# Joining the scan of one batch to the next in a recurrent mixing stage, with interleaved query stages and a closing norm prepared earlier

**Trace summary.** One profiled execution on the slowest core, in us unless ns is written; L12 is line 12 of the kernel. 1 busy time (PEld: TensorE's weight loads), 2 busy tenths in 40 slices (PEclk: granted clock), 3 DMA queues, 4 the chain that ended last, 5 costly groups with the idle time before them and its releaser, 6 DMA issues. The chain is left out here.

```text
span 5035.1 us, 74797 instructions
## 1 busy us (share of the span) xinstructions
PE 4376.1 (87%) x27888; PEld 2763.1 (55%) x27888; DVE 3002.3 (60%) x4464; ACT 2387.2 (47%) x3710; POOL 2012.6 (40%) x1783
## 2 busy tenths in 40 slices
PE   8997799978997799968998899999997488798977
PEld 7886444426886444427886677777776233333332
DVE  2113477734554477734542788888885557666672
ACT  2112377752222377752223788888885122323222
POOL 1112477764443477764434100000002356656562
PEclk9998799999998799989999899999998688898988
DMA  5442333312321433322322211111011210010101
GB/s 209 161 155 103 115 92 100 101 60 83 99 86 68 120 93 96 95 76 71 101 84 97 77 28 49 32 53 32 26 30 60 86 42 34 26 67 26 59 34 50
DMA packets 213693, 387.09 MB, mean 77 GB/s; under 512 B 34720, under 2 KB 78624, under 8 KB 205888
## 3 DMA queue, kind: packets, MB, share of 16 engines
q1 hardware_dynamic: 213312, 381.88, 23.6%
HBM read 278.99 MB, written 102.76 MB: 76 GB/s over the span
## 5 line engine op out<-in xcount | busy, mean ns | idle before, releaser
L730 DVE CUSTOM_DVE_ANT_0 at_unused<-at_score,at_mask 128x1024 f32<-128x1024 f32 x512 | 607.0, 1215 | 294.9 <-PE at_score L556 237.7
L711 ACT ACTIVATE at_probs_t<-at_flat,at_key_bias 128x512 f32<-128x512 f32 x1024 | 649.2, 685 | 266.9 <-PE at_flat L574 256.2
L642 POOL TENSOR_TENSOR at_pair<-at_probs_t 128x512 f32<-128x512 f32 x512 | 642.0, 1287 | 163.1 <-ACT at_probs_t L711 152.5
L1037 DVE CUSTOM_DVE_ANT_0 at_probs<-at_score,at_mask 128x1024 f32<-128x1024 f32 x512 | 617.5, 1220 | 106.4 <-PE at_score L888 80.5
L903 PE MATMUL at_half<-at_ident,at_probs 128*128 128x128 f32 x4096 | 566.3, 282 | 59.2 <-issue 44.1
L996 ACT ACTIVATE at_probs<-at_probs,at_low 128x1024 f32<-128x1024 f32 x512 | 594.4, 1161 | 0.2 <-DVE at_low L1037 0.2
L903 PEld LDWEIGHTS at_half<-at_ident,at_probs 128*128 128x128 f32 x4096 | 450.4, 143 | 186.6 <-DVE at_probs_t L1027 93.8
L574 PE MATMUL at_flat<-at_q_st,at_k_st 128*128 128x512 f32 x1024 | 422.9, 454 | 31.6 <-ACT at_probs_t L711 18.0
L2214 POOL TENSOR_TENSOR mix_y<-mix_r_t,mix_state 128x512 f32<-128x512 f32 x256 | 328.6, 1288 | 252.9 <-DVE mix_state L2375 195.0
L992 ACT COPY at_probs_t<-at_half 128x512 f32<-128x512 f32 x608 | 348.5, 590 | 161.8 <-PE at_half L903 153.6
L981 POOL COPY at_v<-at_v_all 128x128 f32<-128x128 f32 x32 | 9.4, 296 | 970.6 <-PE at_head_out L918 970.6
(11 more groups left out here) (268 smaller groups left out, 8474.0 us busy)
## 6 DMA issues: line engine op xcount, KB each, us to landing
at_k_st<-spill_k SPq DMA_DIRECT2D x384, 128.0 KB, 2.6
at_q_st<-spill_q SPq DMA_DIRECT2D x576, 64.0 KB, 2.3
ff_w_fc<-in_w_fc SPq DMA_DIRECT2D x128, 256.0 KB, 2.7
ff_w_pr<-in_w_pr SPq DMA_DIRECT2D x128, 256.0 KB, 2.9
mix_w_big<-in_m_big SPq DMA_DIRECT2D x31, 1024.0 KB, 4.8
spill_k<-kv_k_hi SPq DMA_DIRECT2D x72, 256.0 KB, 2.0
spill_k<-kv_k_lo SPq DMA_DIRECT2D x72, 256.0 KB, 2.3
spill_v<-kv_v_st SPq DMA_DIRECT2D x72, 256.0 KB, 2.0
```

Of the source, the lines that this page charges most:

```text
L642: last = pool.tensor_tensor(pair[(4 * n + kp) % 3][:, j, :], probs_t[2 * kp % 4][:, j, :], probs_t[(2 * kp + 1) % 4][:, j, :], ALU.add)
L711: act.activation(probs_t[k % 4][:, j, :], flat[j % 2][:, :], ACT.Exp, bias=key_bias[:, col:col + 1], scale=-1.0).then_inc(s_exp, 1)
L730: dve.tensor_tensor_reduce(out=unused[t % 2][:, :], in0=buffer(n, t)[:, :], in1=mask[b % 2][:, :], scale=1.0, scalar=3.0e38, op0=ALU.add, ...
L1037: dve.tensor_tensor_reduce(out=probs[t % RING][:, :], in0=score[:, t % 2, :], in1=mask[b % 2][:, t // HPG, :], scale=1.0, scalar=3.0e38, o ...
```

**Starting point.**

| what | value |
|---|---|
| median of 3 runs | 5040.48 us (5037.9 to 5046.06) |
| profiled execution: its own time, its span | 5037.15 us, 5035.1 us |
| TensorE (PE) busy | 4376.1 us, 87% |
| VectorE (DVE) busy | 3002.3 us, 60% |
| ScalarE (ACT) busy | 2387.2 us, 47% |
| GpSimd (POOL) busy | 2012.6 us, 40% |
| mean granted TensorE clock | 0.925 of full |

**Task.**

```python
# third layer, after the attention
out = out @ Wo + bo
x = out + hidden_state
mu = jnp.mean(x, axis=-1, keepdims=True)
var = jnp.var(x, axis=-1, keepdims=True)
return (x - mu) * jax.lax.rsqrt(var + EPS) * gamma + beta

# fourth layer: time mixing
xa = _ln(x, ln1_w, ln1_b)
sx = jnp.concatenate([state[:, 1:2] - xa[:, :1], xa[:, :-1] - xa[:, 1:]], axis=1)
xxx = jnp.tanh((xa + sx * maa_x) @ maa_w1).reshape(b, l, 5, DM)
xxx = jnp.einsum('blfd,fde->blfe', xxx, maa_w2)
xm = xa[:, :, None] + sx[:, :, None] * (maa_stack + xxx)
xk, xw, xv, xr, xg = (xm[:, :, j] for j in range(5))
w = jnp.exp(-jnp.exp(time_decay + jnp.tanh(xw @ td_w1) @ td_w2))
r, k, v, g = xr @ Wr.T, xk @ Wk.T, xv @ Wv.T, silu(xg @ Wg.T)
def step(s, rkvw):                       # scanned over the 512 tokens
    a = k_t[..., :, None] * v_t[..., None, :]
    out = jnp.einsum('bhi,bhij->bhj', r_t, u * a + s)
    return (a + w_t[..., :, None] * s, out)
x1 = x + groupnorm(out) * g @ Wo.T
# then a second norm, a token shift and three more 512x512 products (Wfk, Wfr, Wfv)
```

**Change tried.** In `time_mix` the loops over batches are joined. The spreads, outer products, gathers, high and low parts and finishes of slot 0 of a batch are issued at their place in the stream of slots, and no longer after the side work that remains at a batch's end. Three of the four receptance quarters of a batch move beside the batch's own scan, and the front of the next batch starts at slot 0. `queries` interleaves the turns of a batch with the projections of the batch before, by halves. `attend_shared` takes over the split of the output weights, the split of batch 0's attention output and the addition of the output bias, on GpSimd; `out_norm` keeps those in buffers held across both, and its normalisation moves from VectorE to ScalarE, which writes into PSUM.

```diff
 # queries
+            for b in range(B):
                 for g in range(4):
...
+                    project(b, g)
+                    if b + 1 < B and g < 2:
+                        turn(b + 1, 2 * g)
+                        turn(b + 1, 2 * g + 1)
...
             for b in range(B):
-                take_q(b)
                 if b + 2 < B:
                     layer_norm(b + 2)
+                take_q(b)
 # attend_shared, GpSimd
+                if n < FT or 2 * G <= n < 2 * G + FT:
+                    hi, lo = (wo_hi, wo_lo) if c < FT else (o_hi, o_lo)
+                    pool.wait_ge(s_raw, 16 * (c + 1))
+                    pool.tensor_copy(hi[:, c % FT, :], raw[:, :]).then_inc(s_rhi, 1)
+                    pool.wait_ge(s_rhi, c + 1)
+                    pool.tensor_tensor(lo[:, c % FT, :], raw[:, :], hi[:, c % FT, :], ALU.subtract).then_inc(s_rlo, 1)
+                if n < B * QT:
+                    pool.tensor_tensor(x_res[:, n // QT, n % QT, :], x_res[:, n // QT, n % QT, :], row[:, 0, :], ALU.add).then_inc(s_bo, 1)
 # out_norm, ScalarE and VectorE
+            def normalise(b):
+                act.wait_ge(s_shift, b + 1)
+                for qt in range(QT):
+                    act.activation(bank[QT * (b % 2) + qt][:, :], x_res[:, b, qt, :], ACT.Identity,
+                                   bias=shift[b % 2][:, qt, :], scale=rstd[b % 2][:, qt, :]).then_inc(s_xn, 1)
...
+            def closed(b, qt):
+                at = QT * b + qt + 1
+                of = bank[QT * (b % 2) + qt]
+                dve.wait_ge(s_xn, at)
+                dve.tensor_tensor(of[:, :], of[:, :], row[:, 1, :], ALU.mult).then_inc(s_mul, 1)
+                dve.wait_ge(s_mul, at)
+                dve.tensor_tensor(x_res[:, b, qt, :], of[:, :], row[:, 2, :], ALU.add).then_inc(s_end, 1)
 # time_mix, the plan
-        "mean": (0, 0.2, 1, 1.2), "g": (0.5, 1.5, 5.5, 9), "var": (5,), "bonus": (6.9, 22.9, 38.9, 54.9), "turn_a": (7.5, 7.6, 7.7, 7.8), "back": (8.5, 8.7, 10, 10.2),
...
+        "mean": (0.2, 0.3, 1.3, 3.1), "r": (60.6, 0.8, 2.3, 4.2), "turn_a": (5.8, 5.9, 6, 6.1), "var": (5.6,), "g": (2.6, 7, 11.2, 13.3), "bonus": (6.9, 22.9, 38.9, 54.9),
...
 # time_mix, TensorE
-                spread_pair(b, 0)
-                spread_pair(b, 2)
+                side = Beside(bonuses(b), quarters(b, 4), *([quarters(b, 3, 1), rest(b - 1)] if b else [quarters(0, f, 1) for f in (2, 0, 3)]),
+                              *([front(b + 1), mixes(b + 1), quarters(b + 1, 0), decays(b + 1), quarters(b + 1, 2), quarters(b + 1, 3, 0, 1)] if b + 1 < B else []))
+                if b == 0:
+                    spread_pair(0, 0)
+                    spread_pair(0, 2)
                 for i in range(SLOTS):
...
+                    n = SLOTS * b + i
+                    if i % 2 == 0 and n + 4 < B * SLOTS:
+                        spread_pair(*divmod(n + 4, SLOTS))
+                    if i % 4 == 1 and n > 4:
+                        gather_quad(*divmod(n // 4 - 1, QUADS))
                     side.take(i)
-                gather_quad(b, QUADS - 1)
                 side.take(END)
+            gather_quad(B - 1, QUADS - 1)
 # time_mix, VectorE
-                dve.wait_ge(s_dec, FT * (b + 1))
-                outer(b, 0)
...
+                    if n + 1 < B * SLOTS:
+                        outer(*divmod(n + 1, SLOTS))
...
-                    if j == 3 and ft:
+                    if j == (3 if ft else 2) and n > N:
                         finish(FT * b + ft - 1)
                     side.take(i)
-                finish(FT * b + FT - 1)
                 side.take(END)
+            finish(FT * B - 1)
```

More of the change, by code:

```diff
@@ L292, in _, with turn @@
             pe.wait_ge(s_const, 32)
-            def turn(b):
-                if norm:
+            def turn(b, ft):
+                if norm and ft == 0:
                     pe.wait_ge(s_xn, b + 1)
-                for ft in range(FT):
[L298 to L309, removed]
-                for g in range(4):
[L311 to L322, removed]
+                if b:
+                    pe.wait_ge(s_hf, 4 * (b - 1) + ft + 1)
+                for qt in range(QT):
+                    src = xn[b % 2][:, qt, ft * P:ft * P + P] if norm else x_res[:, b, qt, ft * P:ft * P + P]
+                    last = pe.transpose(bank[ft][:, qt * P:qt * P + P], src, ident[:, :])
+                last.then_inc(s_tp, 1)
@@ new lines, in project @@
+            def project(b, g):
+                if b == 0 and g == 0:
+                    pe.wait_ge(s_wlo, 1)
+                if b:
+                    pe.wait_ge(s_qf, 4 * (b - 1) + g + 1)
+                of = slice(g * P, g * P + P)
+                for ft in range(FT):
+                    if g == 0:
+                        pe.wait_ge(s_hhi, 4 * b + ft + 1)
+                        pe.wait_ge(s_hlo, 4 * b + ft + 1)
+                    last = three(pe, bank[4 + g][:, :], w_hi[:, ft, of], w_lo[:, ft, of], h_hi[b % 2][:, ft, :], h_lo[b % 2][:, ft, :], ft == 0, ft == FT - 1)
+                last.then_inc(s_pj, 1)
@@ L324, in _ @@
+            for ft in range(FT):
+                turn(0, ft)
+            for b in range(B):
+                for g in range(4):
+                    project(b, g)
+                    if b + 1 < B and g < 2:
+                        turn(b + 1, 2 * g)
+                        turn(b + 1, 2 * g + 1)
         @block.gpsimd
@@ L332, in root, with low_h, low_q @@
                     pool.tensor_tensor(rstd[b % 2][:, :, :], rstd[b % 2][:, :, :], power[:, :, :], ALU.pow).then_inc(s_rstd, 1)
[L334 to L342, removed]
+            def low_h(b, ft):
+                pool.wait_ge(s_hhi, 4 * b + ft + 1)
+                pool.tensor_tensor(h_lo[b % 2][:, ft, :], h_f[:, ft, :], h_hi[b % 2][:, ft, :], ALU.subtract).then_inc(s_hlo, 1)
+            def low_q(b, g):
+                pool.wait_ge(s_qhi, 4 * b + g + 1)
+                pool.tensor_tensor(q_lo[g][:, :], q_f[g % 2][:, :], q_hi[g][:, :], ALU.subtract).then_inc(s_qlo, 1)
             root(0)
             root(1)
-            low_h(0)
+            for ft in range(FT):
+                low_h(0, ft)
             for b in range(B):
-                if b + 1 < B:
-                    low_h(b + 1)
-                low_q(b)
                 if b + 2 < B:
                     root(b + 2)
+                if b + 1 < B:
+                    low_h(b + 1, 0)
+                    low_h(b + 1, 1)
+                low_q(b, 0)
+                low_q(b, 1)
+                if b + 1 < B:
+                    low_h(b + 1, 2)
+                    low_h(b + 1, 3)
+                low_q(b, 2)
+                low_q(b, 3)
         @block.scalar
@@ L358, in _ @@
             act.wait_ge(s_const, 32)
[L360 to L381, removed]
-            for b in range(B):
-                if b + 1 < B:
-                    high_h(b + 1)
-                high_q(b)
+            def high_h(b, ft):
+                act.wait_ge(s_tp, 4 * b + ft + 1)
+                if b:
+                    act.wait_ge(s_hlo, 4 * (b - 1) + ft + 1)
+                if norm:
+                    act.activation(h_f[:, ft, :], bank[ft][:, :], ACT.Identity, bias=vec[:, LB + ft:LB + ft + 1], scale=vec[:, LW + ft:LW + ft + 1]).then_inc(s_hf, 1)
+                else:
+                    act.copy(h_f[:, ft, :], bank[ft][:, :]).then_inc(s_hf, 1)
+                if b >= 2:
+                    act.wait_ge(s_pj, 4 * (b - 1))
+                act.wait_ge(s_hf, 4 * b + ft + 1)
+                act.copy(h_hi[b % 2][:, ft, :], h_f[:, ft, :]).then_inc(s_hhi, 1)
@@ new lines, in high_q @@
+            def high_q(b, g):
+                act.wait_ge(s_qf, 4 * b + g + 1)
+                if b:
+                    act.wait_ge(s_st[g], 32 * b)
+                act.copy(q_hi[g][:, :], q_f[g % 2][:, :]).then_inc(s_qhi, 1)
+            for ft in range(FT):
+                high_h(0, ft)
+            for b in range(B):
+                for half in range(2):
+                    if b + 1 < B:
+                        high_h(b + 1, 2 * half)
+                        high_h(b + 1, 2 * half + 1)
+                    high_q(b, 2 * half)
+                    high_q(b, 2 * half + 1)
@@ L762, in attend, with attend_shared @@
     retire(nc, sems)
-def attend_shared(nc, name, dram, spill):
+def attend_shared(nc, name, dram, x_res, closing, spill):
     G = 8
@@ L806, in attend_shared @@
         v = [sb(f"v{i}", [P, KT, 32]) for i in range(2)]
+        raw = sb("raw", [P, D])
+        row, wo_hi, wo_lo, o_hi, o_lo = closing
         s_const, s_mask, s_mready = sem("const_loaded"), sem("mask_loaded"), sem("mask_ready")
@@ L847, in load_mask, with load_raw @@
                 sp.dma_start(mask[b % 2][:, :, :], dram["mask2"][b]).then_inc(s_mask, 16)
+            def load_raw(c):
+                if c:
+                    sp.wait_ge(s_rlo, c)
+                if c == FT:
+                    for p in range(2):
+                        sp.wait_ge(s_st[p], 16 * HPG * (G // 2))
```

(108 more changed lines are left out.)

91 lines of the change are left out of this document (48 added, 43 removed), and 6 rows, old and new, of the table PLAN.

**Estimate beforehand.** The prediction took TensorE to bound the time mixing. Savings of 42 us (mixing), 25 us (closing norm) and 8 us (query stages) sum to 75 us, giving 4965 us, between 4930 and 4995.

**Outcome.** Run time went down by 2.2%.

The kernel after took 4925.66 us (median of 4 runs, 4919.99 to 4941.13) against 5040.95 us before: 115 us less, a ratio of 0.9775 with a 95% interval of 0.9757 to 0.9792. The forecast was 4965 us, between 4930 and 4995.

The account below looks back on a forecast made before the run.

Parts of the forecast that it names:

- The direction: Whole kernel: faster by over 0.2%, chance 0.93; within 0.2%, chance 0.03.
- the mixing's size: Time mixing: 14 us saved at each of the three boundaries between batches, 42 us in all.
- The mixing's mechanism: Time mixing, batch boundaries: early slots ahead of the drain, receptance quarters and front fill TensorE's gap; 32 us instead of 50.
- 50 us around the step: Time mixing, between batches: TensorE busy for only 33.6 us of this stretch, at a granted clock of 0.80.
- The normed query stages: The two query stages with a norm: interleaving saves 3 us in each.
- The closing norm: Closing norm: earlier products, tighter products and a shorter tail save 25 us together.
- the earlier start: Closing norm: with weights, bias and first batch ready, the products start about 12 us earlier.
- tighter products: Closing norm: products that take 58 us with 45.4 busy run about 8 us tighter.
- the tail: Closing norm: the 18 us of VectorE alone after the products shrink by some 5 us.
- The moved work in the attention for nothing: Attention: GpSimd, busy for 63.3 of 1112 us, takes the moved work at no cost.
- The 2 us that the forecast gave to the third query stage: Third query stage, busy for 45.1 of 54 us: interleaving saves little, 2 us.
- The rival: Mixing and attention: TensorE waits 20 us a boundary, 32 attention units delayed 2 us each; 5131 us; slower, chance 0.04.

**Why the prediction was right in direction and too small in size.**

The main cause of the 115 us is three separate gains: 42 us in the time mixing, 40 us in the two normed query stages and 30 us in the closing norm, by the stage marks (the first DMA of each stage) of the two traces.

**The direction, and the mixing's size: right.** The forecast gave the mixing 42 us for joining its four scans, 14 us at each of three boundaries. The mixing went from 1062.8 to 1020.5 us; the three batches that have a boundary behind them were shorter by 16.7, 13.6 and 13.7 us, and the last one was longer by 4.1.

**The mixing's mechanism: half right, by rows of the wrong place.** The forecast read "50 us around the step" with 33.6 us of TensorE work and meant to fill idle time on TensorE. Two facts contradict it. That stretch, 4300 to 4350 us, begins twelve slots after a step from one batch's scans to the next's; the steps lay at 4237 to 4256, 4485 to 4503 and 4730 to 4748 us, the second of them inside the 196 us that the forecast took as its measure for the inside of a batch. And in the step TensorE was not idle: it was busy for 14.7 of 18 us, mostly with four receptance quarters (the projections that give a batch's receptance, in four parts) that stood ahead of the next batch's first spread, while VectorE waited. Joining the loops with the old slots for the side work shortened the step from 18 or 19 to 1.8 us but gained only 14 us (1048.7 us for the mixing), since the first 16 scans behind each step then took 10 to 13 us more: TensorE did there the work that it had drained at the step, busy for 54.7 instead of 39.7 us in the second batch. Adding only later slots for the group norm, the gate products and the output products brought the mixing to 1014.8 us. The forecast credited the moved receptance quarters and the earlier front instead. With the old slots and the old place of the front the quarters gave 7.5 us of the mixing; with the later slots, and batch 0's own, 11.9 us; in the finished change, nothing. The earlier front cost 17.6 us of the mixing: without it the kernel took 4913.2 instead of 4925.7 us. So the size of 42 us was met by luck: added one after the other, the joined loops, the later slots, the quarters and the earlier front changed the mixing by -14, -34, -12 and +18 us, and the forecast didn't count the largest of these.

**The normed query stages: the step that failed.** The forecast gave them 3 us each, by likeness to the third query stage, which was busy for 45 of 54 us. That stage has no norm. In the normed ones TensorE waited 35.2 us for normalised inputs. Of these, 13.5 us were for batches 2 and 3, because VectorE did the norm of batch b+2 only after it had taken up all products of batch b, which TensorE in turn made after the turns of batch b+1. Another 8.1 us were for batch 1, whose turn stood ahead of the first product. No row of these waits was read. Each stage gained some 20 us, which is 34 us more in all than the forecast had for the two. With the query stages alone put back, the whole took 4975.3 us instead of 4925.7. With only the norm moved ahead of the take-up, and the root with it, it took 4929.5 us; with only the turns and products interleaved, 4946.9 us. By the stage marks the order of the norm alone gives 38 of the 40 us, and the interleaving by itself about half.

**The closing norm: near in size, two of its three terms wrong.** The forecast counted 25 us: 12 for the earlier start, 8 for tighter products, 5 for the tail. The stage lost 30 us. The first product came 14 us earlier within its stage, near the 12 counted. The products did not get tighter: TensorE took 45.5 us for them before and 45.6 after. The forecast had read a window of 58 us with 45.4 us busy as products with gaps; its last 12.6 us were VectorE's work after the last product. The tail, from the last product to the last store's issue, fell by 14 us (27.4 to 13.3), not by 5, and the way from there to the mixing's first weight by 2. VectorE bounded that tail, busy for 27.2 of 27.6 us, and with the normalising moved to ScalarE VectorE's work from the first product on fell from 59.0 to 45.1 us. That the sum came out near is luck in part. These parts were read from the traces and not tried apart.

**The moved work in the attention for nothing: no cost is shown.** The third query stage and the third attention together took 1167.8 us with that work and 1166.8 without it, in one trace each, and other kernels with the work took up to 1177.4. The 2 us that the forecast gave to the third query stage don't show either: with its old code the two took 1168.5 us.

**The rival: not borne out.** It said that in-order waits of TensorE at the early slots would cost 20 us a boundary, and delayed attention units 64 us. The early slots do get longer, by 10 to 13 us a boundary with the old slots for the side work, but the step saves 17 us there; the attention shows 1 us.

The last gather of a batch stood on TensorE behind the run of 24 receptance matmuls, 10.57 us long, both with separate loops and with joined ones and the old slots, and started as that run ended (4493.65 us) or 1.7 us behind it, after a spread and a mean. The Trainium skill, "TensorE: Matmul & The Clock Gate", section "The mechanism" (under packing small matmuls), says that matmuls start and end strictly in program order. The traces agree.

**What to carry to other kernels.**

Look for the instruction that an in-order engine waits for, and ask whether its producer does something else first that depends on that engine's own later output: moving a norm ahead of a take-up was worth 38 us here, with no work removed. A gain at a step between loops is only kept when the side work that used to drain there finds slots that don't crowd the first slots of the next loop; place it by trial, part by part, since one part of this change (the earlier front) cost 18 us and was hidden by the rest. Before reading a window's idle time as gaps, look up the engine's first and last instruction in it. Size a stage by its own waits and never by a sister stage that lacks the operation.

**What was not expected of the hardware.**

In the second normed query stage TensorE's mean granted clock was 0.81 of full with 34 us idle and 0.89 with 18, and the same 256 instructions were busy for 59.3 and 56.2 us. With only the order of the norm changed it was 0.86, and they were busy for 55.4 us. So taking out 14 to 16 us of waits came with 3 to 4 us less of busy time, though not in step with the mean clock. A mean over a window can mislead here: the closing norm's row of 58 us before shows 0.88 and the products alone 0.96, against 0.97 after, and they took 45.5 us in both kernels. The row of 58 us ends with 12.6 us in which TensorE had no work; rows without TensorE work show means of 0.50 to 0.69 here, from the lower of the two levels (1.2 and 2.4 GHz) upwards.
